# Half of the row transform within the multiplication, and half of the low parts made from a PSUM copy

**Profiler page.** One profiled execution on the slowest core, in us unless ns is written; L12 is line 12 of the kernel. 1 busy time (PEld: TensorE's weight loads), 2 busy tenths in 40 slices (PEclk: granted clock), 3 DMA queues, 4 the chain that ended last, 5 costly groups with the idle time before them and its releaser, 6 DMA issues. The chain is left out here.

```text
span 503.3 us, 5977 instructions; the slowest of 8 cores (497.1 to 503.3 us)
## 1 busy us (share of the span) xinstructions
PE 404.5 (80%) x2270; PEld 176.4 (35%) x2270; DVE 411.8 (82%) x500; ACT 176.9 (35%) x195; POOL 227.3 (45%) x110
## 2 busy tenths in 40 slices
PE   1887698446545667567889989999999999999995
PEld 1221263101201211011229545554444444444442
DVE  4577682699999796757867589979999999999995
ACT  0676531200100020001006555565555555555551
POOL 0066500000000000000000899998999999999940
PEclk9988998797978675657999998999999999999999
DMA  8999999999999999999936224443444444442223
GB/s 234 331 339 343 341 340 348 331 333 332 340 340 342 339 335 341 335 331 334 337 119 253 83 87 164 169 167 107 164 160 159 154 161 155 168 155 85 83 103 118
DMA packets 23196, 119.04 MB, mean 237 GB/s; under 512 B 2112, under 2 KB 2368, under 8 KB 10880
## 3 DMA queue, kind: packets, MB, share of 16 engines
q1 hardware_dynamic: 23168, 118.66, 68.8%
HBM read 101.74 MB, written 16.91 MB: 236 GB/s over the span
## 5 line engine op out<-in xcount | busy, mean ns | idle before, releaser
L1289 POOL CAST b_wh<-b_wt 128x1024 f16<-128x1024 f32 x1 | 1.0, 1037 | 214.3 <-DVE b_wt L1184 214.3
L1212 DVE SCALAR_TENSOR_TENSOR b_zl<-b_vb,b_sc,b_zh 128x2048 f16<-128x2048 f32 x31 | 91.6, 2955 | 2.5 <-ACT b_zh L1083 2.5
L1284 POOL TENSOR_TENSOR b_vb<-b_yb 128x512 f32<-128x512 f32 x31 | 85.6, 2762 | 0.0
L1005 PE MATMUL ps<-b_zh,b_wh 128*128 128x512 f16 (+2 forms) x288 | 77.7, 359 | 4.8 <-DVE b_zl L1212 1.9
L1005 PE MATMUL ps<-b_zl,b_wh 128*128 128x512 f16 (+2 forms) x288 | 77.3, 357 | 0.0
L1005 PE MATMUL ps<-b_zh,b_wl 128*128 128x512 f16 (+2 forms) x288 | 77.3, 357 | 0.0
L1099 ACT ACTIVATE b_pm<-ps,stat,b_sc 128x512 f32<-128x512 f32 (+1 forms) x66 | 47.1, 764 | 85.7 <-PE ps L1005 80.3
L595 PE MATMUL ps<-room,cst 128*32 128x512 f32 x256 | 43.5, 787 | 40.2 <-DVE cst L715 25.3
L1283 POOL TENSOR_TENSOR b_vb<-b_yb 128x1024 f32<-128x1024 f32 x31 | 64.8, 2090 | 1.9 <-DVE b_yb L1202 1.3
L1083 ACT ACTIVATE b_zh<-b_vb,b_sc 128x2048 f16<-128x2048 f32 x31 | 61.9, 1997 | 10.1 <-POOL b_vb L1285 10.1
L723 DVE TENSOR_TENSOR m_picked<-ps,cst 128x512 f32<-128x512 f32 x62 | 41.9, 700 | 26.6 <-PE ps L595 25.8
(11 more groups left out here) (156 smaller groups left out, 415.3 us busy)
## 6 DMA issues: line engine op xcount, KB each, us to landing
room<-w_all SPq DMA_DIRECT2D x32, 1024.0 KB, 12.9
late<-w_all SPq DMA_DIRECT2D x32, 1024.0 KB, 12.5
room<-x SPq DMA_DIRECT2D x16, 1024.0 KB, 19.7
b_xt<-x_b SPq DMA_DIRECT2D x16, 1024.0 KB, 5.8
out<-b_ob SPq DMA_DIRECT2D x32, 512.0 KB, 3.4
cst<-constants SPq DMA_DIRECT2D x1, 552.5 KB, 4.6
cst<-constants SPq DMA_DIRECT2D x1, 357.5 KB, 12.1
kw<-kernels SPq DMA_DIRECT2D x1, 144.0 KB, 4.6
```

The costliest lines, as they stand in the source:

```text
L1005: last = nc.tensor.matmul(ps[:, CV + i, at * PH:(at + len(pairs)) * PH], w[:, part, 2 * side:2 * side + 2, :].rearrange("p q o -> p (q o)" ...
L1212: v.scalar_tensor_tensor(z_slot(zl, h), v_slot(h), col["rstd"], z_slot(zh, h), ALU.mult, ALU.subtract).then_inc(z_lo, 1)
L1284: nc.gpsimd.tensor_tensor(vb[:, h % VB, :, 2, :], even, odd, ALU.add)
```

**Old kernel.**

- median of 3 runs: 504.11 us (503.64 to 506.27)
- profiled execution: 505.04 us, span of its slowest core 503.3 us
- busy share of PE / DVE / ACT / POOL: 80% / 82% / 35% / 45%
- window 155 to 235 us (multiplication): DMA share: 1.00, at 332 to 342 GB/s
- window 340 to 460 us (loop), 120 us: PE, DVE, ACT, POOL busy: 120.0, 120.0, 62.6, 118.4 us

**Task.**

```python
x = x + spectral(group_norm(x))    # x: 8 x 256 x 256 x 64, 32 groups
#   spectral: rfft2; 32 lowest ky, 64 kx (32 positive, 32 negative) times complex 64x64 weights per mode; irfft2
x = x + conv3x3(group_norm(x))     # 64 to 64 channels
```

**Modification.**

`om` and `th` are laid out anew and `th` becomes a tile of the whole program. The ky 0 to 15 of the row transform are made in `phase_m`, in eight steps after modes 20 to 27, and copied to the upper 32 of each 64 partitions of `th` by ScalarE. `phase_b` transforms ky 16 to 31, in four groups, all ahead of the loop; the copies are split piece by piece between ScalarE and VectorE. The multiplication has 15 weight slots instead of 16, and its constants `eh` are loaded earlier. From step 3 on, ScalarE copies half of each high part to PSUM as fp32, and VectorE makes that half of the low part from the copy. The fp32 taps `wt` lie in PSUM; their high and low parts are made by ScalarE and VectorE, no longer by GpSimd.

```diff
-SLOTS = 16
+SLOTS = 15
-            for n in range(NX, SLOTS):
-                if n == NX + 4:
-                    sync.wait_ge(turned, NTR + GIVEN)
+            for n in (8, 9, 10, 11, 14, 12, 13):
+                if n == 12:
+                    sync.wait_ge(hdft_done, NHG + GIVEN)
...
+            def early_over_kx(j):
+                m, g = j // (EARLY // 2), j % (EARLY // 2)
...
+                else:
+                    pe.wait_ge(early_taken, j)
+                for i in range(EG):
+                    last = nc.tensor.matmul(ps[:, EARLY_BANK, i * P:(i + 1) * P], om[:, 0, QUARTERS * (EG * g + i):QUARTERS * (EG * g + i + 1), :, :].rearrange("p a f y -> p (a f y)"),
+                                            con("eh")[:, m * P:(m + 1) * P], start=True, stop=True)
+                last.then_inc(early_done, 1)
             for n in range(NKY):
                 multiply(n)
+                if 0 <= n - EARLY_FROM < EARLY:
+                    early_over_kx(n - EARLY_FROM)
...
+            def take_early(j):
+                m, g = j // (EARLY // 2), j % (EARLY // 2)
+                act.wait_ge(early_done, j + 1)
+                for a in range(QUARTERS):
+                    src = ps[32 * a:32 * a + 32, EARLY_BANK, :].rearrange("p (i m e r) -> p e m r i", i=EG, e=2, r=ROWS // 2)
+                    for e in range(2):
+                        at = QUARTERS * EG * g + a
+                        last = nc.scalar.activation(th[64 * e:64 * e + 32, 16 * m:16 * m + 16, :, at:at + QUARTERS * (EG - 1) + 1:QUARTERS], src[:, e, :, :, :], ACT.Copy)
+                last.then_inc(early_taken, 1)
...
-    NTH = C // 2 // CT
+    NTH = C // QUARTERS // CT
-    T_BANKS = (4, 6, 2, 6, 4, 6, 2, 2)
-    T_ACT = (2, 4, 5, 6, 7)
-    T_AT = {2: 6, 5: 7}
+    T_BANKS = (4, 6, 2, 6)
+    T_DVE = (2, 4, 0, 2)
+    COPY_BANK, COPIED_FROM = 2, 3
...
-        y_bank_of = lambda h: 2 if h in (1, 3) else 0
+        y_bank_of = lambda h: 2 if h == 2 else 0
...
             over_kx(0)
             over_kx(1)
-            group_sums()
+            norm_sum()
             over_kx(2)
+            over_ky(0)
             over_kx(3)
-            over_kx(4)
-            over_ky(0)
-            over_kx(5)
             over_ky(1)
             over_ky(2)
-            keep_running(8)
             over_ky(3)
-            keep_running(10)
+            keep_running(12)
             for k in range(NBLK):
                 for i in ORDER[:2]:
                     product(k, i)
                 if k + LEAD < NH:
                     over_ky(k + LEAD)
-                if k in T_AT:
-                    over_kx(T_AT[k])
...
                 nc.scalar.activation(z_slot(zh, h), v_slot(h), ACT.Copy, scale=col["rstd"]).then_inc(z_hi, 1)
+                if h >= COPIED_FROM:
+                    act.wait_ge(z_hi, h + 2)
+                    act.wait_ge(z_lo, h + 1)
+                    nc.scalar.activation(hi_copy, z_slot(zh, h, half_rows(1)), ACT.Copy).then_inc(z_hi_copied, 1)
...
             take_t(0)
-            take_t(1)
             root_sd()
+            take_t(1, 4, 6)
             root_fro()
+            take_t(1, 6, 8)
             take_t(2)
-            take_t(3)
-            take_t(4)
+            high_taps()
             high_first(0)
             high_first(1)
-            take_t(5)
+            take_t(3)
+            high(1)
...
             def low(h):
                 dve.wait_ge(z_hi, h + 2)
-                v.scalar_tensor_tensor(z_slot(zl, h), v_slot(h), col["rstd"], z_slot(zh, h),
-                                       ALU.mult, ALU.subtract).then_inc(z_lo, 1)
+                if h < COPIED_FROM:
...
+                for e, hi in ((0, z_slot(zh, h, half_rows(0))), (1, hi_copy)):
+                    if e == 1:
+                        dve.wait_ge(z_hi_copied, h - COPIED_FROM + 1)
+                    v.scalar_tensor_tensor(z_slot(zl, h, half_rows(e)), v_slot(h, half_rows(e)), col["rstd"], hi,
+                                           ALU.mult, ALU.subtract).then_inc((z_lo_half, z_lo)[e], 1)
```

More of the change, by code:

```diff
@@ L27 @@
 NX = 8
-SLOTS = 16
+SLOTS = 15
+ROOM_SLOTS = 8
 RUN = 8
@@ L44 @@
 LATE_CONST = CW["eh"][0]
+EH_END = CW["eh"][1]
 def constants():
@@ L70, in constants @@
     f = np.concatenate([np.cos(a) * twice, -np.sin(a) * twice], 0)
+    f = f.reshape(2, 2, NKY // 2, W).transpose(1, 0, 2, 3).reshape(2 * NKY, W)
     put("fi", np.concatenate([f, f], 0))
@@ L94 @@
 LAST_BANK = 3
+QUARTERS = 4
 class Chain:
@@ L133, in program @@
         xc = sb("xc", [P, NKX, NKY])
-        om = sb("om", [P, C // 2, 2, 2, NKY])
+        om = sb("om", [P, 2, C, 2, NKY // 2])
+        th = sb("th", [P, H // ROWS, ROWS // 2, C])
         oc = sb("oc", [P, NKX, NKY])
@@ L137, in program @@
         stat = sb("stat", [P, 3])
-        late_consts_in = sem("late_consts_in")
+        late_consts_in, eh_in = sem("late_consts_in"), sem("eh_in")
         with ExitStack() as ctx_am:
-            room = ctx_am.enter_context(nc.sbuf_tensor("room", [P, SLOTS // 2 * SLOT_WORDS], F32))
-            late = ctx_am.enter_context(nc.sbuf_tensor("late", [P, SLOTS // 2 * SLOT_WORDS], F32))
+            room = ctx_am.enter_context(nc.sbuf_tensor("room", [P, ROOM_SLOTS * SLOT_WORDS], F32))
+            late = ctx_am.enter_context(nc.sbuf_tensor("late", [P, (SLOTS - ROOM_SLOTS) * SLOT_WORDS], F32))
             x_in = [sem(f"x_in{u}") for u in range(NX)]
@@ L146, in program @@
             setup(nc, x, cst_in, ker, ps, cst, con, ones, halves, taps, w_sq, xt, x_in)
-            phase_a(nc, x, w_all, ps, con, ident, ones, mean0, dev0, room, late, xt, xc, om, oc, x_in, w_in)
-            phase_m(nc, w_all, cst_in, late_consts_in, ps, cst, con, ident, ones, taps, mean0, dev0, room, late, xc, om, oc, terms, stat, w_in)
-        phase_b(nc, x_b, out, late_consts_in, ps, con, halves, taps, w_sq, dev0, om, oc, xc, terms, stat)
+            phase_a(nc, x, w_all, ps, con, ident, ones, mean0, dev0, room, late, xt, xc, om, th, oc, x_in, w_in)
+            phase_m(nc, w_all, cst_in, late_consts_in, eh_in, ps, cst, con, ident, ones, taps, mean0, dev0, room, late, xc, om, th, oc, terms, stat, w_in)
+        phase_b(nc, x_b, out, late_consts_in, ps, con, halves, taps, w_sq, dev0, om, th, oc, xc, terms, stat)
 def load_x(eng, x, xt, x_in, n):
@@ L159, in weight_slot @@
     u = n % SLOTS
-    half = (room, late)[u // (SLOTS // 2)]
-    return half[:, u % (SLOTS // 2) * SLOT_WORDS:(u % (SLOTS // 2) + 1) * SLOT_WORDS]
+    part, at = (room, u) if u < ROOM_SLOTS else (late, u - ROOM_SLOTS)
+    return part[:, at * SLOT_WORDS:(at + 1) * SLOT_WORDS]
 def setup(nc, x, cst_in, ker, ps, cst, con, ones, halves, taps, w_sq, xt, x_in):
@@ L231, in _, with phase_a @@
             nc.vector.tensor_copy(w_sq[:, :], ps[:, 2, 0:1])
-def phase_a(nc, x, w_all, ps, con, ident, ones, mean0, dev0, room, late, xt, xc, om, oc, x_in, w_in):
+def phase_a(nc, x, w_all, ps, con, ident, ones, mean0, dev0, room, late, xt, xc, om, th, oc, x_in, w_in):
     CB = 4
@@ L257, in phase_a @@
         acc = late[:, 3 * chunk:4 * chunk]
-        gw = late[:, 4 * chunk:4 * chunk + C * P].rearrange("p (c k) -> p c k", c=C)
-        gh_halves = (om[:, :, :, :, :].rearrange("p o a f y -> p (o a f y)").rearrange("p (c k) -> p c k", k=P), sb("a_gh", [P, C // 2, P]))
+        gw = th[:, :, :, :].rearrange("p h r c -> p (h r c)").rearrange("p (c k) -> p c k", c=C)
+        gh_halves = (om[:, :, :, :, :].rearrange("p h o f y -> p (h o f y)").rearrange("p (c k) -> p c k", k=P),
+                     late[:, 4 * chunk:6 * chunk].rearrange("p (c k) -> p c k", k=P))
         gh = lambda c, n: gh_halves[c // (C // 2)][:, c % (C // 2):c % (C // 2) + n, :]
@@ L520, in turned_modes, with phase_m @@
             for f in range(2) for a in range(2)]
-def phase_m(nc, w_all, cst_in, late_consts_in, ps, cst, con, ident, ones, taps, mean0, dev0, room, late, xc, om, oc, terms, stat, w_in):
+def phase_m(nc, w_all, cst_in, late_consts_in, eh_in, ps, cst, con, ident, ones, taps, mean0, dev0, room, late, xc, om, th, oc, terms, stat, w_in):
     TQ = 4
@@ L544, in phase_m @@
     PIECES = [(4 * p, 4 * p + 4) for p in range(7)] + [(28, 31), (31, 32)]
+    YH = NKY // 2
+    EARLY_FROM, EARLY_BANK, EG = 20, 3, 4
+    EARLY = C // QUARTERS // EG * 2
     CROSS_ORDER = (1, 2, 3, 0, 4, 5, 6, 7, 8)
@@ L561, in phase_m @@
         last_reduced = sem("last_reduced")
+        early_done, early_taken = sem("early_done"), sem("early_taken")
+        own = lambda n: om[:, n // YH, :, 0, n % YH]
         block = ctx.enter_context(nc.Block())
@@ L574, in _ @@
                 sync.dma_start(weight_slot(room, late, n), w_all[n]).then_inc(w_in[n % SLOTS], 16)
-            sync.dma_start(cst[:, LATE_CONST:], cst_in[:, LATE_CONST:]).then_inc(late_consts_in, 16)
+                if n == NBK * (EARLY_FROM - 4):
+                    sync.dma_start(cst[:, LATE_CONST:EH_END], cst_in[:, LATE_CONST:EH_END]).then_inc(eh_in, 16)
```

(119 more changed lines are left out.)

14 lines of the change are left out of this document (2 added, 12 removed).

**Estimate beforehand.** Loads were taken to bound the multiplication, one chain the stretch before the loop, TensorE the loop. Terms 3.5 + 4.7 + 0.8 = 9 us off 504.1; 495.5 us was predicted, range 491.5 to 501.

**After the run.** Run time went up by 1.3%.

The kernel after takes 510.33 us against 503.97 us, median of 10 runs each: a ratio of 1.0126, with a 95% interval of 1.0109 to 1.0142. It is slower by 1.3%, where 495.5 us had been forecast.

The account below looks back on a forecast made before the run.

Parts of the forecast that it names:

- The same 16 copies of 0.59 us: Ahead of the loop, the first column transform still needs 16 copies of 0.59 us each, shared by two engines.
- the first column transform would wait for copies and no longer for TensorE: Ahead of the loop: two groups of row matmuls needed instead of four, so copies, not TensorE, hold up this transform.
- The gain of 3 to 4 us ahead of the loop: First pixel sum near 276 instead of 279.4 us, the loop's second block 3 to 4 us earlier; 3.5 in the sum.
- 0.2 us off VectorE per block: In the loop: the 3.0 us low part, half with one operand from PSUM, perhaps 0.2 us shorter, off TensorE's path.
- TensorE bounds the loop, so two groups of 2.35 us are saved: TensorE bounds the loop without a gap; two groups of row matmuls leave it, taking 4.7 us off the path.
- the expected 5.5 us: In the loop: 4.7 us from two groups of row matmuls removed, and some 0.8 us of a slowed block.
- The early steps fit into the multiplication: Half of the row transform, with its copies, goes under the multiplication's loads, where TensorE and ScalarE have room.
- One weight slot fewer: In the multiplication: should not starve a queue that holds 15 slots when the multiplication begins.
- ScalarE's extra copy fits into its idle time: In the loop: ScalarE's added copy for the low part fits the time in which ScalarE is idle.
- The way to 507 us: In the loop: waits around ScalarE's copy stretch each of 29 blocks by 0.4 us over 6.36; slower had chance 0.05.
- the terms: The savings summed: 3.5 us ahead of the loop, 4.7 and 0.8 in the loop, 9 us off 504.1.
- The 0.8 us for a block slowed by a group: In the loop: some 0.8 us saved because a block is no longer slowed by a group of row matmuls.

**Why the prediction was wrong.**

**The main cause.** The kernel after is slower, 510.3 us against 504.0, mainly because its new copies write the results of the row transform to SBUF at every fourth fp32 place, and so take 1.05 us instead of 0.59 on ScalarE and 1.04 instead of 0.68 on VectorE. These copies stand on the chain ahead of the loop. With the same copies writing side by side, and nothing else changed, the kernel took 500.9 us, where the kernel after, run again, took 509.7 (on these two chips the kernel before took 499.4 and 499.9). The way from the start of the last phase to the first whole low part took 25.4 us instead of 34.1. The Trainium skill's page SBUF — State Buffer, under Specifications (TRN2), says that SBUF has 16-byte cachelines, of which two accesses in a row must hit one for full bandwidth. The trace agrees: four fp32 apart, no two writes of a run share 16 bytes, and the copy takes 1.8 times as long on ScalarE and 1.5 times on VectorE.

**"The same 16 copies of 0.59 us" was the step that failed first.** The forecast took the duration from copies that wrote eight channels in a row and gave it to copies that write eight channels with gaps; the slice with its step stood in the diff. That the first column transform would wait for copies and no longer for TensorE was right. It made the wrong size decisive: from the start of the phase to that transform the kernel after took 14.1 us, and with side-by-side writes 9.7 us.

**The slow copies cost a second time, through the clock.** TensorE waited 4.95 us for them. It had been at its 2.4 GHz level and was then granted 0.50 to 0.52, the 1.2 GHz level, for 10 us: the first column transform took 2.08 us, four row matmuls 1.06 instead of 0.55. With side-by-side copies it waited 0.95 us there and kept 1.00 through the next 10 us, and the transform took 1.13 us. In two more traces with slow copies (the kernel after run again, and with whole low parts) TensorE waited 4.99 and 4.94 us and was granted 0.50 behind that too.

**The gain of 3 to 4 us ahead of the loop was rightly reasoned but for the size of the copies.** With side-by-side writes the stretch is 25.4 us against 29.1 in the kernel before: 3.7 us.

**"0.2 us off VectorE per block" had the wrong sign.** This is the second cause. The forecast expected a low part to get faster when half of it takes one operand from PSUM. But two halves take 1.94 + 1.27 = 3.21 us where the whole took 3.00, and VectorE's block went from 6.45 to 6.57 us (an instruction starts some 0.07 us before the one ahead of it ends, so the difference is smaller than that of the durations). With whole low parts again, and without ScalarE's copies for them, the kernel took 505.2 us instead of 509.7. VectorE had no pause before the half from PSUM (0.0 us in a window of 120), so those copies didn't hold it up.

The shortest durations in the traces, at the end where GpSimd has finished, show why: 2.34 us for the whole, 1.28 for a half from SBUF, 1.27 for a half from PSUM. PSUM is no faster as a source, and the second instruction costs 0.2 us. Beside GpSimd the whole takes 3.00 us and the half from SBUF 1.94: 0.66 us more in both. What sets this loss is how much of a GpSimd operation is still to run when the low part starts (us):

| low part | rest of GpSimd's operation | duration, and the shortest | loss |
|---|---|---|---|
| whole, kernel before, core 3 | 0.86 | 3.00, 2.34 | 0.66 |
| first half, kernel after, core 2 | 0.86 | 1.94, 1.28 | 0.66 |
| whole, kernel after with whole low parts, core 7 | 0.79 | 2.94, 2.35 | 0.59 |
| whole, kernel before, core 6 | 0.43 | 2.58, 2.35 | 0.23 |

In all four the loss is the rest less 0.20 us: VectorE seems to wait for GpSimd's operation to end, however long its own is, so halving the low part removes none of it. The Trainium skill's page SBUF — State Buffer, under SBUF: two separate sides, says that VectorE, with two inputs from SBUF, and a GpSimd operation that reads SBUF exclude each other from a shared port pair for a whole instruction. The trace agrees: the half from PSUM, with one input from SBUF, takes 1.27 us beside GpSimd as without it, and the GpSimd operation that waits got shorter with the half, 2.26 us instead of 3.1 to 3.3.

**"TensorE bounds the loop, so two groups of 2.35 us are saved" was wrong.** In 120 us of the loop of the kernel before TensorE and VectorE were busy throughout, and GpSimd for 118.2 (not 118.4, as the table ahead has it). TensorE needed 6.36 us a block, but VectorE needed 6.45 on the slowest core, and its lag came out only at the end, where the chain turned to a low part at 478.52 us. Without the groups and with whole low parts (and the copies side by side) the loop's chain runs through GpSimd at 6.37 us a block, and the way from the low part of step 1 to that of step 31 took 192.1 us instead of 194.6 on the slowest core of the kernel before: of the expected 5.5 us, 2.5 are seen there and 1.4 behind it (13.1 instead of 14.5 us). But two cores of the kernel before took 190.8 and 190.9 us for the same way with the groups in the loop, and so did all eight cores of the kernel before with 15 slots on another chip. Against them the loop gained nothing, and what is left of the change gains only ahead of it.

**What held.** The early steps fit into the multiplication to within about 1 us: without them the last phase started at 261.9 us in the mean, with them at 261.9 to 263.2 on the two later chips (264.5 in the first trace, where the kernel before had 262.7). One weight slot fewer costs nothing measurable: the kernel before with 15 slots took 0.9998 of its time (0.9983 to 1.0013). ScalarE's extra copy fits into its idle time. The way to 507 us that was named, by waits of the second half for ScalarE's copy, didn't occur: VectorE never paused before that half, and it is ScalarE that waits for VectorE, 33.9 us in a window of 120.

**The sum.** Some 9 us less were forecast (the terms give 495.1 us, 495.5 was named), 6.4 more were measured. With both causes undone (and the output's channels in another order) the kernel took 496.0 us, 0.8% less than the kernel before on the same chip. That this lies near the forecast is luck: the kernel before took 499.4 us there and not 504.1, and the gain is that ahead of the loop. The 0.8 us for a block slowed by a group was not measured by itself.

**What to carry to other kernels.**

Read the step of the innermost write in a diff before taking a duration from a row: an equal count of elements is not an equal copy. An engine that is always busy is the limit only if the others would run faster without it; compare the periods of all engines that a block passes through before counting work taken off one of them as time. Where two engines hinder each other, compare with a moment at which one rests, and see whether the loss goes by element or by what is left of the other's operation; splitting an operation helps only against the first, starting it at another moment against the second.

**What the runs showed of the hardware that was not expected.**

The kernel before has two paces in its loop, with the same instructions. Groups of 330 to 450 us of the kernel before, core 0 and then core 6 of one execution:

```profile
L1284 POOL TENSOR_TENSOR b_vb<-b_yb 128x512 f32<-128x512 f32 x20 | 64.5, 3223 | 0.0
L1212 DVE SCALAR_TENSOR_TENSOR b_zl<-b_vb,b_sc,b_zh 128x2048 f16<-128x2048 f32 x19 | 57.4, 3019 | 0.0
```

```profile
L1283 POOL TENSOR_TENSOR b_vb<-b_yb 128x1024 f32<-128x1024 f32 x20 | 78.8, 3940 | 0.0
L1212 DVE SCALAR_TENSOR_TENSOR b_zl<-b_vb,b_sc,b_zh 128x2048 f16<-128x2048 f32 x19 | 49.2, 2590 | 0.0
```

On core 0 the low part starts 0.85 us before the end of GpSimd's first operation and takes 3.02 us in the mean, GpSimd's second operation waits for it, and the loop's low parts span 193.3 us. On core 6 the low part starts 0.43 us before the end of GpSimd's third operation and takes 2.59 us, GpSimd's first operation waits, and they span 190.8. Six cores ran in the first manner (193.3 to 194.7 us) and two in the second. In the traced run of the kernel before with 15 slots on another chip all eight ran in the second:

```profile
L1213 DVE SCALAR_TENSOR_TENSOR b_zl<-b_vb,b_sc,b_zh x31: 2353/2639/3419, 290.9 to 481.7; 128x2048 f16<-128x2048 f32 x31
```

This fits the 499.4 to 499.9 us of the kernel before on those chips, against 504.0, and so the larger ratio of the kernel after there. It isn't shown: the kernel before itself has no trace on those chips, and what makes a core fall into one or the other stays open. The other surprise is that a write step of 16 bytes slows ScalarE and VectorE to nearly the same, 1.05 and 1.04 us for 512 elements in a partition, from 0.59 and 0.68.
